# Moving preparations to other places in the engines' orders, in an attention block on eight cores

## What was changed

No operation is added or taken out. In the order of the kernel: the second x is loaded before the v weights; GpSimd normalises the x of batch b+2 ahead of the last two Gram-Schmidt steps of batch b rather than behind them; the v of the first batch goes to another bank of PSUM, so that its x is transposed back without waiting for v; the x of batch 1 is transposed behind the first transposes and third pair of scores of batch 0; VectorE's splitting of W1 stands later in the last batch; the end of Gram-Schmidt stands earlier in the second stage; and ScalarE's normalised rows (`yn_out`) of batches 1 and 2 stand ahead of copies of the gelu's result (`gT_high`).

```diff
 SyncE
             load_bias_tile(0, 0, 0)
+            load_x01(sp, 1)
             for dst, src in loads_v:
                 sp.dma_start(dst, src).then_inc(s_load_v, 16)
             load_bias_tile(0, 0, 1)
             for dst, src in loads_uv:
                 sp.dma_start(dst, src).then_inc(s_load_uv, 16)
-            load_x01(sp, 1)
 GpSimd
                 for place in GS_PLACES:
                     if place == "n" and b == B - 1:
                         inv_std2(0)
+                    if place == "t" and b + 2 < B:
+                        inv_std(b + 2)
+                        normalise_x(b + 2)
                     gs_place(b, place)
-                if b + 2 < B:
-                    inv_std(b + 2)
-                    normalise_x(b + 2)
 VectorE
             def v_out(b):
                 dve.wait_ge(s_vp, b + 1)
+                source = tp_ps[1] if b == 0 else prep_ps
                 for t in range(QT):
-                    ins = nc.vector.tensor_tensor(vt[:, b % 2, t, :, 0:HD], prep_ps[:, t].rearrange("p (h d) -> p h d", d=HD),
+                    ins = nc.vector.tensor_tensor(vt[:, b % 2, t, :, 0:HD], source[:, t].rearrange("p (h d) -> p h d", d=HD),
...
             xT_out(first)
+            nc.vector.memset(vt[:, :, :, :, HD + 1:VW], 0.0)
+            nc.vector.memset(vt[:, :, :, :, HD:HD + 1], 1.0)
             q_out(first)
             k_out(first)
-            nc.vector.memset(vt[:, :, :, :, HD + 1:VW], 0.0)
-            nc.vector.memset(vt[:, :, :, :, HD:HD + 1], 1.0)
...
                     x2_out(b - 2)
-                xres_out(b)
+                if b >= 1:
+                    xres_out(b)
...
                 if b == B - 1:
-                    split_up_weights(0)
                     stats2(0)
...
                 reduce_head(b, 9)
                 if b == B - 1:
-                    split_up_weights(1)
+                    split_up_weights(0)
...
                 reduces(b, (12,))
+                if b == B - 1:
+                    split_up_weights(1)
                 gs_rows(b, "q")
...
+            reduces(first, (0, 1))
+            dve.wait_ge(s_load_v, 16 * len(loads_v))
+            v_out(first)
             stats(1)
             stats_end(1)
-            reduces(first, (0,))
-            dve.wait_ge(s_load_v, 16 * len(loads_v))
-            v_out(first)
-            reduces(first, (1,))
+            xres_out(first)
+            reduces(first, (2,))
             gs_begin()
-            reduces(first, (2,))
...
                 if tail:
                     gT_rest(b - 1, 3)
+                if b == 1:
+                    gs_solution()
...
                 if b == 1:
-                    gs_solution()
                     bases_out()
 ScalarE
             act.wait_ge(s_tp, H * B)
+            yn_out(1)
             gT_high(zero, 0)
             ctxT_out(last)
-            yn_out(1)
             tanh_pair(zero, 2)
             gT_high(zero, 1)
             hT_out(1)
             tanh_pair(zero, 3)
+            yn_out(2)
             gT_high(zero, 2)
...
                 if tail:
                     gT_high(b - 1, 3)
-                if b == 1:
-                    yn_out(2)
 TensorE
             def project_v(b):
...
+                target = tp_ps[1] if b == 0 else prep_ps
                 for t in range(QT):
                     for c in range(DC):
-                        ins = mm(prep_ps[:, t], xT[:, c, t * P:(t + 1) * P], wv[:, c], start=(c == 0), stop=(c == DC - 1))
+                        ins = mm(target[:, t], xT[:, c, t * P:(t + 1) * P], wv[:, c], start=(c == 0), stop=(c == DC - 1))
...
             def x_back(b):
-                pe.wait_ge(s_v, b + 1)
+                pe.wait_ge(s_qev if b == 0 else s_v, b + 1)
...
             project_v(first)
+            x_back(first)
             gs_gram()
-            x_back(first)
...
-                if prep:
+                if prep and b >= 1:
                     x_transpose(b + 1)
                 transposes(b, 0)
                 scores(b, 2)
+                if b == 0:
+                    x_transpose(1)
+                    pe.wait_ge(s_v, 1)
                 transposes(b, 1)
```

## What the kernel has to compute

```python
# block 1, per batch of S=256 rows, D=256, 16 heads of 16, F=1024
x = ln(src) * (1 + scale(timestep)) + shift(timestep)
q, k, v = x @ Wq + bq, x @ Wk + bk, x @ Wv + bv
probs = softmax(mask(q @ k.T / 4 + attention_bias))     # bias: 16 x 256 x 256 per batch
x = x + (probs @ v) @ Wo + bo
h = ln(x) * g2 + beta2
y = x + gelu2(h @ W1 + b1) @ W2 + b2                    # gelu2(u) = u * sigmoid(1.702 u)
# block 2
U_o, V_o = gram_schmidt(U), gram_schmidt(V)             # 256 x 32 each
basis = U_o @ V_o.T
strength = sigmoid(relu(mean(y) @ gate_w1.T + gate_b1) @ gate_w2.T + gate_b2) * sigmoid(safety)
out = y + strength * ((y @ basis) @ basis.T[:, :32] @ resp_w.T + resp_b + safety_bias)
```

## Where the time went without the edit

| | |
|---|---|
| time, median of 3 runs | 275.6 us (275.27 to 276.8) |
| the profiled execution: its time, span of its slowest core | 274.58 us, 272.8 us |
| spans of the eight cores | 261.3 to 272.8 us |
| TensorE matmul busy | 222.5 us, 82% |
| VectorE busy | 150.9 us, 55% |
| ScalarE busy | 139.5 us, 51% |
| GpSimd busy | 110.1 us, 40% |
| chain that ended last, by engine | PE 50%, DMA 11%, SPq 11%, DVE 11%, ACT 7%, issue 5%, POOL 5% |

### One profiled run, no edit

The page is one execution under the profiler, slowest core; times in us unless marked ns, Lnnn a source line. Parts: engine busy times, 40 slices in busy tenths (PEclk is TensorE's granted clock), DMA queues, the critical chain, the costliest instruction groups (busy, mean ns, idle before and its releaser), DMA issues.

```text
span 272.8 us, 4682 instructions; the slowest of 8 cores (261.3 to 272.8 us)
## 1 busy us (share of the span) xinstructions
PE 222.5 (82%) x1507; PEld 170.0 (62%) x1507; DVE 150.9 (55%) x520; ACT 139.5 (51%) x325; POOL 110.1 (40%) x308
## 2 busy tenths in 40 slices
PE   7988699996497978797879848967959599999762
PEld 7965467654275646474556533647849489999751
DVE  1436536565266456546554558636578445496643
ACT  1201426396366096582585923976874154384520
POOL 1401233376552377553463538778586100010000
PEclk9979559999889799998888986999988856999985
DMA  6979972899804899525999300000000000010111
GB/s 129 282 202 315 314 235 81 229 213 332 278 3 152 210 221 339 196 79 176 221 313 328 84 6 1 2 0 2 0 2 2 0 0 0 4 38 0 41 38 38
DMA packets 32456, 34.82 MB, mean 128 GB/s; under 512 B 5200, under 2 KB 26928, under 8 KB 32432
## 3 DMA queue, kind: packets, MB, share of 16 engines
q1 hardware_dynamic: 31584, 34.00, 43.5%
q10 hardware_dynamic: 848, 0.53, 1.1%
HBM read 29.54 MB, written 4.98 MB: 127 GB/s over the span
## 4 chain that ended last, share of the span: by engine, by line
PE 50%; DMA 11%; SPq 11%; DVE 11%; ACT 7%; issue 5%; POOL 5%; DVEq 0%; POOLq 0%; ACTq 0%
PE bank L1529 10%; PE bank L1516 8%; DMA stack<-qk_d 7%; PE bank L1365 6%; SPq L360 6%; PE bank L1314 4%; SPq L318 4%; PE bank L1416 3%; DMA respT<-in_resp_wT 3%; PE bank L1296 3%; PE bank L1285 2%; PE bank L1339 2%; DVE ring L630 2%; PE bank L1374 2%; ACT ring L1022 2%
## 5 line engine op out<-in xcount | busy, mean ns | idle before, releaser
L1022 ACT ACTIVATE ring<-ring,nmax 128x256 f32<-128x256 f32 x128 | 56.2, 501 | 23.4 <-DVE nmax L630 23.4
L630 DVE CUSTOM_DVE_ANT_0 ring<-bank,ring 128x256 f32<-128x256 f32 x128 | 46.9, 407 | 18.8 <-PE bank L1299 13.2
L1314 PE MATMUL bank<-ident,ring 128*128 128x128 f32 x256 | 44.1, 301 | 3.9 <-ACT pT L1027 3.1
L1027 ACT ACTIVATE pT<-bank 128x512 f32<-128x512 f32 x52 | 30.6, 591 | 28.4 <-PE bank L1314 28.2
L1314 PEld LDWEIGHTS bank<-ident,ring 128*128 128x128 f32 x256 | 30.7, 151 | 17.0 <-issue 6.6
L398 POOL TENSOR_TENSOR gd<-grow,expo 64x1 f32<-64x1 f32 x32 | 19.2, 599 | 51.9 <-DVE grow L543 51.9
L1516 PE MATMUL bank<-hT_parts,w_high 128*128 128x256 f32 x128 | 26.3, 305 | 0.5 <-DVE hT_parts L755 0.5
L1285 PE MATMUL bank<-maskb,identb 128*128 128x512 bf16 x64 | 21.1, 415 | 4.9 <-DVE nmax L630 4.7
L1516 PEld LDWEIGHTS bank<-hT_parts,w_high 128*128 128x128 f32 x128 | 21.4, 206 | 2.2 <-issue 1.2
L1073 ACT ACTIVATE work<-bank,b1t 128x256 f32<-128x256 f32 x32 | 13.4, 470 | 16.7 <-PE bank L1516 16.7
L1529 PE MATMUL bank<-w_high,gT_high 128*128 128x256 f32 x64 | 19.8, 310 | 0.5 <-DVE w_rest L748 0.5
(11 more groups left out here) (173 smaller groups left out, 459.7 us busy)
## 6 DMA issues: line engine op xcount, KB each, us to landing
ring<-in_fside SPq DMA_DIRECT2D x16, 1024.0 KB, 12.0
stack<-qk_d SPq DMA_DIRECT2D x24, 256.0 KB, 6.2
qk_d<-qk_high SPq DMA_DIRECT2D x9, 256.0 KB, 2.1
w<-in_W SPq DMA_DIRECT2D x2, 1024.0 KB, 11.9
qk_d<-qk_low SPq DMA_DIRECT2D x6, 256.0 KB, 2.2
xt<-in_x SPq DMA_DIRECT2D x4, 256.0 KB, 6.7
out<-pT SPq DMA_DIRECT2D x4, 256.0 KB, 2.2
wada<-in_W_ada ACTq DMA_DIRECT2D x1, 512.0 KB, 6.8
```

Source lines behind the costliest of these rows:

```text
L630: nc.vector.tensor_tensor_reduce(out=v, in0=score_ps[h % HG][:, qt], in1=v, scale=-1.0, scalar=ROW_MAX_NEG, op0=ALU.add, op1=ALU.min, accu ...
L1022: nc.scalar.activation(v, v, ACT.Exp, bias=nmax[:, b % 2, h, qt:qt + 1], scale=-1.0).then_inc(s_exp, 1)
L1027: nc.scalar.activation(pT[:, h % (2 * HG)], tp_ps[h % 2], ACT.Copy).then_inc(s_pta, 1)
L1314: ins = nc.tensor.transpose(tp_ps[h % 2][:, kt, qt * P:(qt + 1) * P], ring[:, slot, qt, h % CH, kt * P:(kt + 1) * P], ident[:])
```

## A guess before measuring

The prediction took the three middle batches to be bound by orders rather than by one engine. Gains of 15 us, less charges of 3.5 and 2.5 us, gave 9 us less: 266.6 us, range 261 to 272.5.

## Timing with the edit

Run time went down by 3.5%.

The changed kernel took 263.98 us, median of 5 runs (261.85 to 268.61), against 275.6 us before (274.64 to 276.8, 5 runs). The ratio is 0.965, 95% interval 0.9562 to 0.9737: faster by 3.5%, about 9.6 us. In some executions the cores of one die (0 to 3, or 4 to 7) show a lower granted clock than those of the other; the ratios leave such executions out, so they can differ from the quotient of two medians (which would make it 11.6 us), and the profiled execution of the kernel before is one of them (medians 0.892 on cores 0 to 3, 0.931 on cores 4 to 7).

What follows compares the result with a forecast made beforehand.

Steps and rivals of the forecast that it cites:

- The normalised x of batches 2 and 3: GpSimd normalises before two Gram-Schmidt steps, ending TensorE waits of 4.0 and 2.0 us; 3.0 and 2.0 us counted.
- allowance of 1.0 us for a late residual copy: Batch 2: of TensorE's 4.0 us wait only 3.0 counted back, because the residual copy it also needs is late.
- The W1 split: Last batch: VectorE's 2.7 us wait for weights and TensorE's 3.6 us wait behind it go; 3.5 us gained.
- The first batch: Scores precede TensorE's 2.4 us wait for the residual copy; less idling may help the low clock; 3.5 us gained.
- The end of Gram-Schmidt: Second stage: the end of Gram-Schmidt, now earlier, frees 3.2 us, of which 3.0 us count.
- ScalarE's rows ahead of the gelu copies: ScalarE would stand 4 us for GpSimd's scale and about 1.4 us ahead of the first copy; 3.5 us charged.
- Longer waits on the Gram-Schmidt rows: VectorE waits longer for Gram-Schmidt rows in shorter batches; 2.5 us charged as loss.
- The strongest way to the other side: Early waits only move to bias and gather transfers, giving nothing; ScalarE's standing costs in full: 278 us; 0.08 chance of slower.

## Looking back

### Why the prediction was right, and which of its terms were off

The forecast was 266.6 us, 9 less than before; the kernel took 263.98 us, which is 11.6 us less by the medians and 9.6 us by the ratio of 0.965.

The main cause is that TensorE no longer stands still in three places where its next operand came late on another engine, and that it no longer runs at half its clock after two of these waits. The normalisation of x, the context behind the W1 split and the end of Gram-Schmidt each stood behind other work in its engine's order. With the normalisation put back alone the kernel took 270.53 us, with the end of Gram-Schmidt put back alone 269.78 us, and with the W1 split put back the last batch's stage grew from 67.3 to 72.8 us, against 263.98 us and 67.3 us with all moves. The normalisation and the W1 split alone, moved in the kernel before, brought it to 267.68 us. In the kernel before, the clock behind the wait at the W1 split was 0.50 to 0.60 for 7.2 us on seven of the eight cores, and 0.51 to 0.77 behind the wait for the end of Gram-Schmidt on all eight; in the changed kernel it is 1.00 on every core in both places. Much of the gain is there: of the 5.5 us that the W1 split costs its stage when it is put back, 1.7 are idle time of TensorE, and of the 6.1 of the end of Gram-Schmidt 2.2; for the rest TensorE is busy with the same matmuls for longer.

Term by term, in what a stage lost or gained from before to after, mean of the eight cores:

- **The normalised x of batches 2 and 3, 5.0 us forecast.** TensorE waited for it because GpSimd did two Gram-Schmidt steps first. The stage that holds both waits, from the first scores out of the stacked layout to the x transposes of batch 3, lost 3.5 us (46.9 to 43.4), and got 4.2 longer when this move alone was put back. The waits are gone. The mechanism holds, and so does the prediction's allowance of 1.0 us for a late residual copy: TensorE's waits for VectorE's residual in that stage grew from 0.3 to 1.3 us. The size was put 1.5 us too high, as the waits, 6.0 us on the slowest core, are 4.7 us as a mean of the cores.
- **The W1 split, 3.5 us forecast.** VectorE stood for weights ahead of it, and TensorE for the context behind it. The stage from the x transposes of batch 3 to the first W1 product lost 3.9 us, and got 5.5 longer when this move alone was put back: there the slowest core stood 4.68 us, with a granted clock of 0.50 for 7.2 us behind it. That 3.5 came near 3.9 is luck in part. The prediction took the wait itself for the gain, but TensorE's idle time in that stage fell by only 0.6 us (13.4 to 12.8; 14.5 with the move put back): the long wait is gone, and the waits for VectorE's other work, behind the split in its new place, grew from 4.3 to 7.2 us (3.9 with the move put back). The rest of the gain is the clock. The times of that run scatter too much (264.11 to 274.3 us) to weigh it, so this size rests on the trace.
- **The first batch, 3.5 us forecast.** The prediction had scores queued behind TensorE's wait of 2.4 us for the residual copy, and a low clock from 30 to 49 us. From the first q projection to that of batch 1 the way is 2.8 us shorter, but only 0.8 us on cores 4 to 7, as cores 0 to 3 had a low clock there in the profile before; with the first batch put back alone it is 3.6 us longer, on both dies, and the kernel took 267.43 us. The reason given was half right. The x of batch 1 isn't transposed any sooner (31.0 us before, 31.3 after): the wait of 2.4 us for the residual copy has become one of 2.2 us for the normalised x. What is gained is that transposes and scores now run ahead of that wait, that a wait of 1.5 us for v is gone, which the prediction did not name, and that no core has a granted clock under 0.82 from 30 to 49 us; with the first batch put back, four of the eight had 0.57 to 0.64, and with only the normalisation and the W1 split moved, 0.64 to 0.66.
- **The end of Gram-Schmidt, 3.0 us forecast.** This is the step that was sized wrong. The stage from the first W2 product to the row transposes of batch 3 lost 4.2 us, and put back alone this move cost 6.1. The prediction counted TensorE's wait of 3.2 us and stopped there. On the slowest core before, the granted clock was still 1.00 over the wait, and 0.52 for the 10.2 us from them on: TensorE was busy for 10.14 of these, mostly at the 1.2 GHz level. In the changed kernel it did that stretch in 7.0 us at 1.00, the 2.4 GHz level. The Trainium skill, "TensorE: Matmul & The Clock Gate", Part 1, says that the array passes half of its clock pulses after standing idle and all of them when it is kept busy. This trace agrees on the fall, with 0.52 behind a wait of 3.2 us and 1.00 without one; on the rise it differs, as TensorE was recorded busy for nearly all of the 10.2 us and still had 0.52.
- **ScalarE's rows ahead of the gelu copies, a loss of 3.5 us forecast.** The stage from the first W1 product to the first W2 product grew by 2.9 us (18.5 to 21.4), and with the rows put back alone it was 18.5 us again and the kernel took 260.67 us. ScalarE stood 2.0 us ahead of the rows of batch 1 and 4.0 us for the scale of those of batch 2, and the W2 split and TensorE's down projection came late. This one part of the change makes the kernel slower.
- **Longer waits on the Gram-Schmidt rows, a loss of 2.5 us forecast.** As far as the traces show, this step failed. VectorE's waits for these rows did grow, from 17.7 to 20.2 us, most of it in the stage of the first item (2.7 to 5.7 us, and 2.9 with the normalisation put back). But the prediction charged VectorE's wait as lost time of the kernel. What TensorE lost is the 1.0 us of later residuals in that stage, which the first item holds already; a further loss is not shown, and the rows were not tried by themselves. Nor were shorter batches, the reason given, all of it: on one core GpSimd now normalises x just ahead of the step for whose row VectorE then stands 3.48 us.

So the net of 9 came near by balance, which is luck. The charge of 2.5 us for the Gram-Schmidt rows didn't come on top, the end of Gram-Schmidt gave 1.2 us more than was counted, ScalarE's rows cost 0.6 less and the W1 split gave 0.4 more; the normalisation gave 1.5 less, the first batch 0.7 less, and two stages that the sum left out grew by 0.4 and 0.9. The strongest way to the other side, that transfers take back what the early waits give, is refuted: TensorE's waits for the gathered q and k were 7.1 us before and 7.4 after, and with the first batch put back only 0.6 of the 3.6 us was made up at the next gather.

What stays open: the W1 split's share of the time, as against its share of the stages; which of the first batch's moves gives its gain; and why the end of Gram-Schmidt is worth 6.1 us of its stage with ScalarE's rows in their new places (24.5 against 18.4) but 4.5 with the rows in their old ones (23.2 with only the normalisation and the W1 split moved, against 18.7 with only the rows put back). In both cases the stretch behind the wait accounts for much the same (2.6 and 2.2 us), so most of the difference lies ahead of the wait.

### What to carry to other kernels

When TensorE waits for a small operation on another engine, look at what stands ahead of it in that engine's order: here new places for a normalisation, a weight split, the end of Gram-Schmidt and the first batch's preparations took 3.5% off, with no operation removed. Count a standstill of TensorE together with the stretch behind it, at the clock that the profile grants there; the wait of 3.2 us for the end of Gram-Schmidt cost 6.1. Look also at what an operation moved forward pushes back on its own engine: where the normalisation was moved forward, VectorE waited 3.0 us longer for Gram-Schmidt rows, and TensorE 1.0 us longer for VectorE. And move an operation forward only as far as its own operand comes: ScalarE's rows, put ahead of a copy that others needed, waited 4.0 us for theirs and cost 3 us.

### What the hardware showed that was not expected

A busy TensorE can stay at the low clock for long, and not equally long on every core. In the kernel before, after a wait of 3.2 us, the slowest core was busy 10.14 of 10.20 us and was granted 0.52 over the whole of them; after the same wait cores 5 to 7 did that stretch in 7.4 us at 0.77. With no wait it took 7.0 us at 1.00, in the changed kernel.

GpSimd's small operations stretch while VectorE splits weights. On each core of the changed kernel a GpSimd operation that takes 0.26 us elsewhere took 2.77 us once, beside VectorE's 2.28 us split of W2:

```profile
193.46 2.77 POOL L408 TENSOR_SCALAR gab<-gt,gab 64x1 f32<-64x1 f32 x1
```

The Trainium skill, "SBUF — State Buffer", section "SBUF: two separate sides", says that VectorE and GpSimd share a pair of ports which one of them holds for a whole instruction while the other is blocked, where VectorE's instruction has two inputs in SBUF and GpSimd's reads SBUF. This row agrees with it: VectorE's rest of the gelu (from 193.29 us) and the split right behind it both have two inputs in SBUF, and the row, which begins 0.17 us after the one, ends at 196.23 us, 0.05 us after the other.
